# A fused attention and feed-forward layer on eight cores: the last sums and the last product of V move into Q's first tile, and Q's first tokens are loaded sooner

### What is the reference?

```python
xn = _layernorm(_layernorm(x), ln_g, ln_b)
q = xn @ Wq.T + bq;  k = xn @ Wk.T + bk;  v = xn @ Wv.T + bv
q = softmax(q.reshape(B, T, H, d), axis=-1)
k = softmax(k.reshape(B, T, H, d), axis=1)          # over the tokens
attn = einsum('bnhd,bnhl->bhdl', k, v)
x = x + (xn0 + einsum('bnhd,bhdl->bnhl', q, attn))  # xn0: x normalised once
n = _layernorm(x)
x = x + (silu(n @ wg.T) * (n @ wu.T)) @ wd.T        # hidden width 3072, int32 weights / 127
```

### What does the change do?

The sums of `esum` and `attend` of the last chunk are taken out of V's loop and issued in Q's first tile, after the first 12 of its 24 matmuls. VectorE's reciprocal of the second sequence's sums moves behind the last pieces. Q's first four token tiles are loaded two at chunk 28 and two at chunk 29 of V, where before one was loaded at each of chunks 28 to 31.

```diff
--- before.py
+++ after.py
@@ -453,11 +453,10 @@
                     max_row(1)
                 if h == 0 and c > 0:
                     attend(c - 1)
-                if h == 0 and (c + 1) % CPS == 0:
-                    sums_done(c // CPS)
+                if h == 0 and c + 1 == CPS:
+                    sums_done(0)
             if c == NDT + 1:
                 bias_col()
-        attend(NCH - 1)
 
         def y_part(c, n):
             s, i, bank = c // CPS, YSLOT[c], pb[6 + n % 2]
@@ -503,6 +502,9 @@
                                      start=d == 0 and (a, v) == (0, 0), stop=last, skip_group_check=True)
                         if last:
                             i.then_inc(*e_proj("q", n))
+                    if n == 0 and d == 3:
+                        sums_done(1)
+                        attend(NCH - 1)
                     if b >= 2 and d % 2 == 1:
                         turn += 1
                         for x in y_due(0, turn):
@@ -725,6 +727,10 @@
             e.tensor_sub(out=kl[:, c % 3, :], in0=kl[:, c % 3, :],
                          in1=m_bc[:, c // CPS, :]).then_inc(*e_kshift(c))
 
+        def inverse_sums(s):
+            w.wait_ge(*e_small.at("sums", s))
+            e.reciprocal(out=rk[:, s, :], in_=pb[6 if s == 0 else 4][:, 0:NDT]).then_inc(*e_vown("rk", s))
+
         def attend_done(s):
             b0 = 4 + 2 * s
             w.wait_ge(*e_vown.at("rk", s))
@@ -772,10 +778,8 @@
                     max_row(1)
                 if h == 0 and c > 0 and c % CPS == 0:
                     attend_done(c // CPS - 1)
-                if h == 0 and (c + 1) % CPS == 0:
-                    s = c // CPS
-                    w.wait_ge(*e_small.at("sums", s))
-                    e.reciprocal(out=rk[:, s, :], in_=pb[6 if s == 0 else 4][:, 0:NDT]).then_inc(*e_vown("rk", s))
+                if h == 0 and c + 1 == CPS:
+                    inverse_sums(0)
                 if h == 0 and c + 1 < NCH:
                     shift(c + 1)
             if 1 <= c <= NDT:
@@ -788,6 +792,7 @@
                 e.tensor_add(out=bq_col, in0=bq_in_col, in1=pb[7][:, 0:NDT]).then_inc(*e_bias("q"))
             for n in pieces_at(c):
                 piece_sum(n)
+        inverse_sums(1)
         attend_done(1)
 
         def y_part(c, n):
@@ -1453,8 +1458,9 @@
                 load_xt(NCH + c + 4)
             if c + 2 < NCH:
                 load_k(c + 2)
-            if c >= NCH - 4:
-                load_xt(2 * NCH + c - NCH + 4)
+            if c in (NCH - 4, NCH - 3):
+                for j in range(2):
+                    load_xt(2 * NCH + 2 * (c - NCH + 4) + j)
             if 1 <= c <= NDT:
                 load_weight("q", c - 1, e_wlow.at("v", NDT - 2 + (c - 1) % 2))
             if c == NDT + 1:
```

### Where does the old version spend its time?

One profiled execution on the slowest core, in us unless ns is written; L12 is line 12 of the kernel. 1 busy time (PEld: TensorE's weight loads), 2 busy tenths in 40 slices (PEclk: granted clock), 3 DMA queues, 4 the chain that ended last, 5 costly groups with the idle time before them and its releaser, 6 DMA issues.

```text
span 2918.0 us, 42588 instructions; the slowest of 8 cores (2905.0 to 2918.0 us)
## 1 busy us (share of the span) xinstructions
PE 2845.8 (98%) x14538; PEld 1324.3 (45%) x14538; DVE 1537.9 (53%) x2272; ACT 917.0 (31%) x1195; POOL 559.7 (19%) x458
## 2 busy tenths in 40 slices
PE   6999999999999999999999999999999999999999
PEld 2444445444444444444444444444444444444444
DVE  5666545434224524664366436663233557777776
ACT  3222211000135534443344424442222323333332
POOL 0111122222111213222222222222222111111111
PEclk9999999999999999999999999999999999999999
DMA  6778789788747887897988887878534454444443
GB/s 195 224 225 230 207 236 256 190 234 203 186 153 224 215 244 230 211 235 196 275 212 223 225 254 207 231 192 250 174 119 120 143 186 146 145 143 146 144 144 116
DMA packets 454581, 575.42 MB, mean 197 GB/s; under 512 B 202048, under 2 KB 343888, under 8 KB 453472
## 3 DMA queue, kind: packets, MB, share of 16 engines
q1 hardware_dynamic: 434528, 503.40, 59.6%
q0 software_dynamic: 19552, 69.28, 9.4%
q10 hardware_dynamic: 288, 0.01, 0.0%
HBM read 348.73 MB, written 196.62 MB: 187 GB/s over the span
## 4 chain that ended last, share of the span: by engine, by line
PE 79%; DMA 7%; DVE 6%; issue 3%; SPq 3%; ACT 1%; POOL 0%; DVEq 0%; ACTq 0%; POOLq 0%
PE pb L541 45%; PE pb L340 20%; PE pb L502 11%; DMA hb<-s_g 2%; DVE hr L931 2%; PE pb L476 1%; SPq L1574 1%; DMA s_g<-hf 1%; PE pb L392 1%; DVE hsum L922 1%; DMA qc<-s_qT 1%; DMA s_wd<-wb 1%; DMA ntr_f<-npr 1%; DMA wb<-wd 0%; DMA wkst<-Wk 0%
## 5 line engine op out<-in xcount | busy, mean ns | idle before, releaser
L541 PE MATMUL pb<-nx,ring 128*128 128x512 bf16 x5376 | 1176.5, 380 | 19.2 <-DVE ps L902 8.7
L541 PEld LDWEIGHTS pb<-nx,ring 128*128 128x128 bf16 x5376 | 522.5, 98 | 642.8 <-issue 29.7
L340 PE MATMUL pb<-w,xt 128*128 128x512 bf16 x3024 | 664.8, 381 | 5.2 <-DMA xt<-hl 5.2
L541 PE MATMUL pb<-wdn,hr 128*128 128x512 bf16 x2688 | 583.0, 380 | 7.5 <-DMA wdn<-s_wd 3.9
L340 PEld LDWEIGHTS pb<-w,xt 128*128 128x128 bf16 x3024 | 294.7, 98 | 361.0 <-issue 14.5
L541 PEld LDWEIGHTS pb<-wdn,hr 128*128 128x128 bf16 x2688 | 263.1, 98 | 327.2 <-issue 12.4
L1186 ACT COPY ps<-pb 128x512 f32<-128x512 f32 x336 | 194.4, 584 | 506.3 <-PE pb L541 502.2
L1336 POOL TENSOR_TENSOR ps<-ps 128x512 f32<-128x512 f32 x112 | 163.1, 1456 | 981.5 <-ACT ps L1186 981.5
L502 PE MATMUL pb<-xt,w 128*128 128x512 bf16 x1536 | 337.2, 380 | 2.0 <-DMA xt<-s_xT 2.0
L1340 POOL TENSOR_TENSOR ps<-ps 128x512 f32<-128x512 f32 x112 | 158.3, 1413 | 382.5 <-ACT ps L1186 380.8
L502 PEld LDWEIGHTS pb<-xt,w 128*128 128x128 bf16 x1536 | 149.6, 98 | 178.6 <-issue 4.3
(11 more groups left out here) (96 smaller groups left out, 1957.8 us busy)
## 6 DMA issues: line engine op xcount, KB each, us to landing
ring<-s_wgu SPq DMA_DIRECT2D x96, 896.0 KB, 6.0
s_g<-hf SPq DMA_DIRECT2D x192, 256.0 KB, 6.8
hb<-s_g SPq DMA_DIRECT2D x64, 768.0 KB, 6.9
x<-x SPq DMA_DIRECT2D x64, 512.0 KB, 6.6
xt<-s_xT SPq DMA_DIRECT2D x64, 512.0 KB, 7.7
nx<-s_n SPq DMA_DIRECT2D x28, 1024.0 KB, 14.6
s_wgu<-wb SPq DMA_DIRECT2D x24, 896.0 KB, 7.2
s_xT<-xt POOLq DMA_DIRECT2D x32, 512.0 KB, 4.6
```

The costliest lines, as they stand in the source:

```text
L340: i = e.matmul(pb[bank], tile[:, a, k, :], wsl[slot][:, b, k, hs[h]], start=k == 0 and (a, b) == (0, 0), stop=last, skip_group_check=True)
L541: i = e.matmul(bank, lhsT, rhs, start=m in OPENS and n == 0, stop=n == len(pairs) - 1, skip_group_check=True)
```

### How long did it take before?

| what | value |
|---|---|
| time, median of 3 runs | 2919.2 us (2915.84 to 2923.68) |
| the profiled execution | 2919.54 us, span 2918.0 us (slowest core), fastest core 2905.0 us |
| TensorE matmuls (PE) | 2845.8 us busy, 98% of the span |
| VectorE, ScalarE, GpSimd | 1537.9, 917.0, 559.7 us busy |
| K and V projection (L340) | 664.8 us busy in 3024 matmuls, idle before them 5.2 us |
| Q projection (L502) | 337.2 us busy in 1536 matmuls, idle before them 2.0 us, ended by the token load |
| mean granted clock of TensorE | 0.994 to 0.996 of full speed on the eight cores |

### What was predicted before the run?

TensorE is busy almost throughout, so its gaps and the clock behind them cost the time: 6.2 us less, about 4.5 with some clock lost again, 7.5 with a sooner piece; 6 taken, giving 2913 us, range 2906 to 2920.

### What happened to the run time?

Change in run time: -0.21%.

| | before | after |
|---|---|---|
| time, median of 14 runs each | 2920.4 us | 2916.1 us |
| ratio after to before | | 0.9979 (95% interval 0.9969 to 0.9988) |
| the profiled execution | 2919.5 us | 2913.3 us |
| spans of the eight cores | 2905.0 to 2918.0 us | 2893.8 to 2911.7 us |
| mean granted clock | 0.994 to 0.996 | 0.996 to 0.997 |

The ratio is worth 6.1 us of 2919. The medians still hold disturbed runs and the ratio does not, so the ratio is the figure to go by. The kernel became a little faster, by about 0.2%.

What follows compares the result with a forecast made beforehand.

Steps and rivals of the forecast that it cites:

- the likeliest case: Whole kernel: a time within 0.3% of before, chance 0.75; faster by over 0.3% had 0.2, slower 0.05.
- the wait that stays: Before chunk 31's product: TensorE waits from 753 to about 756.4 us for VectorE's last eviction of V.
- The first fall: End of V: granted clock at 0.53 for 6 us, costing 2.8 us, should be gone; 1.5 to 2.8 may return.
- the crowded stretch: End of V: the early token loads leave it, so VectorE's weight piece may come up to 3 us sooner.
- the piece that comes sooner: VectorE at V's end: the weight piece holding the last eviction may come up to 3 us sooner, gain 7.5 us.
- The other side: End of V: earlier token loads delay weight pieces and last evictions by some 8 us, time 2922 us.

Runs made afterwards that it cites:

- the whole change and the late piece: The changed kernel with VectorE forming weight piece 33 behind V's last two evictions instead of ahead of them; ratio to before 0.9966, stretch 57.6 us.
- early loads and the late piece: The kernel before with early token loads and weight piece 33 formed behind V's last two evictions, sums and last product in V; ratio 0.9971, stretch 61.6 us.

### Why was the prediction right in its size, and where it was wrong?

**The outcome and its cause.** The change made the kernel 0.21% faster, 6 us. The main cause is the earlier loading of Q's tokens: with the loads alone, sums and last product left in V, the kernel took 0.9982 of before (0.9972 to 0.9992). The stretch around the end of V, from the product of chunk 29 to ScalarE's eviction of Q's tile 6, fell from 68.6 to 63.1 us (means of eight cores), against 62.4 with the whole change. Before, SyncE gave out the fourth token load behind two stores of weight pieces, since its queue is in program order. Core 3 before, SyncE's queue, merged and then the end of it alone:

```profile
739.36 8.04 SPq L1418 DMA_DIRECT2D s_wd<-wb  x2
747.50 0.51 SPq L1402 DMA_DIRECT2D xt<-s_xT  x1
```

```profile
747.04 0.36 SPq L1418 DMA_DIRECT2D s_wd<-wb  x1
```

The 8.04 us are not spent on stores, each of which takes SyncE 0.36 us. The second store has to wait until VectorE has formed its piece, and VectorE waits for the load of that piece:

```profile
745.19 1.77 DVE L755 TENSOR_TENSOR wb<-wb 128x512 bf16<-128x512 bf16 x5 [3.88 <-DMA wb<-wd]
```

That sum ends at 746.96 us, the store starts at 747.04 and the token load at 747.50. On all eight cores the store starts 0.08 us after the sum. The token load landed 12.0 us later, at 759.5, and Q began at 759.62. So the tokens were late because their load stood in a queue behind a store that waited for another engine. Giving out that one load a chunk sooner, ahead of the stores, was worth 3.9 us of the stretch by itself.

**Right: the size.** It was forecast as 6 us, 2913, and the ratio gives 6.1 us, inside the range of 2906 to 2920 and within 0.3%, the likeliest case. That Q and the feed-forward would neither add to the gain nor take from it was right too: from Q's tile 6 to its last the time is 306.2 us before and after, and behind that it is 1810.2 and 1809.4 us.

**Right: the wait that stays.** The forecast let TensorE wait again, for 3.4 us, for VectorE's last eviction behind Q's first 12 matmuls and the sums. It did, 2.0 to 4.0 us on the eight cores, mean 2.7 (all waits for VectorE: 2.8 us, before 2.6). With the weight piece that holds VectorE formed behind the evictions, on top of the change, the wait was gone on seven of eight cores, the stretch took 57.6 us and the ratio to before was 0.9966 (0.9954 to 0.9979).

**Right: the clock.** The first fall (0.53 for 6 us) went, and some was lost again behind the new gap: the slow clock cost 4.5 us before and 2.2 after. The half level shows in the rows: with the move but late tokens, core 0 took 5.28 us for 12 matmuls of 512 columns at a granted clock of 0.50, and core 3 took 2.75 us at the full clock after the whole change. The Trainium skill, "TensorE: Matmul & The Clock Gate", section "Wait — 56ns, not 53.3ns?", gives 426.7 and 215.7 ns from start to start for 512 columns at the two levels. By that an estimate for 12 of them is 5.1 and 2.6 us, and the trace is 0.2 us above both.

**Wrong: which part earns it.** The forecast counted the change as one new order, in which the loads only had to be there and might bring "up to 3 us" by leaving the crowded stretch. Moving the sums and the product, the part it spoke of most, adds 0.7 us on top of the loads, which is within the scatter of the cores, and costs 2.0 us without them (stretch 70.6 us, 11.2 us of waiting for tokens, ratio 1.0004 (0.9994 to 1.0014)). The reason: the move lets TensorE reach VectorE's late eviction sooner, and it waits there. Once VectorE is free the same move is worth 4.0 us (61.6 against 57.6 us).

**Mis-sized: the piece that comes sooner.** That the piece may come "up to 3 us sooner" was put beside rows of core 3 alone. There the piece ended 25.9 us into the stretch before and 23.1 after, 2.7 us sooner; over eight cores it is 24.4 and 23.7, so 0.6 us. Two more terms were read from core 3 alone, with errors that nearly cancelled: its wait for GpSimd's sum was 2.16 us and for the tokens 1.98, against 1.5 and 2.7 over eight cores. The forecast had 4.5 us without the sooner piece and 7.5 with it, and took 6 without a reason for that point between them. That it met 6.1 so closely was in part luck.

**The other side did not come.** The feared loss was that the earlier token loads would push the weight pieces back and the last evictions with them by some 8 us. The piece that holds VectorE ended 0.6 us sooner, not later. There was no idle room where the loads went: on core 3 before, the DMA share was 1.03 from 716 to 732 us. The fourth token load took 11.8 to 15.8 us to land after the change and 11.1 to 13.6 before, but it was given out at 713 to 720 us, and so no core had to wait for it. The Trainium skill, "Trainium Kernel Development and Optimization", section "Key Constraints", says that transfers from all issuing queues run on the same 16 DMA engines and interleave. The trace fits with that: while the fourth token load of core 3 was under way before, from 747.5 to 759.5 us, the share stood at 1.01.

**Open.** 1.5 us of the gain of the early loads, seen mostly as a shorter wait for VectorE, is not settled between less traffic and the scatter between cores.

### What carries over to other kernels?

Where several engines hand over at one place, each wait hides the next: find the one that ends last and follow it back, here from a transfer to the store in front of it in SyncE's program, to VectorE's sum and to the load of a weight piece, and mend that first. A long row of a queue can be a wait and not work: list its instructions one by one. Work moved to fill a gap earns only the time until the next in-order engine releases it, so look at what that engine is waiting for before moving anything; here one piece sum put two evictions later was worth more on top of the change (62.4 to 57.6 us of the stretch) than the whole move, though on the kernel before it gained nothing clear (68.6 to 67.9 us). When the gain is smaller than the spread of cores, measure the touched stretch on every core and check that the rest is constant.

### What did the runs show of the hardware?

A gap costs TensorE more than its length. Before, 6.8 us of waiting in the stretch went with 4.5 us of matmuls at the slow clock; after the change 2.8 us went with 2.2; and about 3 us of small f32 matmuls without a gap left the clock at 1.00. A wait of 9.7 to 12.7 us for tokens, in the kernel with the move alone, went with only 1.9 us of slow clock. In this stretch one gap cost about the same whether it was 2.8 or 11.2 us long, and several short gaps were dearer than one long one. Even a short one can cost this much: with the whole change and the late piece the one core that still waited, 1.1 us, lost 1.8 us to the slow clock. With early loads and the late piece another core waited 0.94 us and lost 0.2.
